# Splitting the last weight tile too, and moving mask lists, stationary halves and weight sums of a perceiver layer

### Which function is being tuned?

```python
# x (2, 128, 2048), ctx_4096 (2, 2048, 2048), weight and mask (2048, 2048), FF = 7168
x = x + matmul(fake_quant(layernorm(x)), fake_quant(ctx_4096))           # stage 1
block_mask = mask.reshape(nb, 32, kb, 32).sum(axis=(1, 3)) > 0
w_masked = weight * repeat(repeat(block_mask, 32, 0), 32, 1)
x = x + einsum('bsk,nk->bsn', layernorm(x), w_masked)                     # stage 2
x = x + (silu(h @ (gate_t * gate_s).T) * (h @ (up_t * up_s).T)) @ (down_t * down_s).T   # h = layernorm(x)
```

### Which lines change?

SPLIT now covers tile 15 as well, which has no fp32 product any more. Tile 14's halves get buffers of their own (in the place of stage 1's tiles), tile 15 takes the buffers of tile 12. TensorE takes batch 0 through tiles 13, 14 and 15 and then batch 1 bank by bank through the same three (before: 14 and 15). From tile 5 on VectorE makes the list of live blocks for two tiles at once, and ScalarE sums a mask three tiles ahead of its weights. Batch 0's part of x is split by VectorE alone, between the last context tiles of stage 1; ScalarE makes the high part of batch 1's only. The first group's sums t1, t2 and t3 are made in two halves with a semaphore for each; t1 moves behind batch 1's normalisation, t2 behind the sum xs4, and the second group's t1 behind c12_add of the first. ScalarE's first SiLU comes one pair of copies later.

```diff
@@ -32,7 +32,7 @@
...
 LATE = 1
-SPLIT = range(2, KT - 1)
+SPLIT = range(2, KT)
 CHUNKS = FT // 4
...
@@ -95,8 +99,8 @@
...
         blk_tot = sb("blk_tot", [P, KT * 2], F32)
-        blk_on_t = sb("blk_on_t", [P, 2, BLK], F32)
-        blk_on = sb("blk_on", [P, NBLK], F32)
+        blk_on_t = sb("blk_on_t", [P, 4, BLK], F32)
+        blk_on = sb("blk_on", [P, 2 * NBLK], F32)
         stats = sb("stats", [P, B, NB * 6], F32)
...
@@ -126,6 +130,13 @@
...
+        def high_of(k):
+            return w_hi_third[:, :] if k == KT - 2 else w_hi[:, 0 if k == KT - 1 else k % 2, :]
+        def low_of(k):
+            return w_lo_third[:, :] if k == KT - 2 else w_lo[:, 0 if k == KT - 1 else k % 2, :]
...
@@ -517,9 +531,9 @@
...
                 if k in SPLIT:
-                    for xs, ws in ((xt_hi, w_hi), (xt_lo, w_hi), (xt_hi, w_lo)):
-                        last = nc.tensor.matmul(out, xs[:, k - SPLIT.start, rows], ws[:, k % 2, cols],
-                                                start=False, stop=False)
+                    for n, (xs, ws) in enumerate(((xt_hi, high_of(k)), (xt_lo, high_of(k)), (xt_hi, low_of(k)))):
+                        last = nc.tensor.matmul(out, xs[:, k - SPLIT.start, rows], ws[:, cols],
+                                                start=False, stop=k == KT - 1 and n == 2)
                     return last
...
@@ -554,15 +568,15 @@
...
             stage2_row_tile(1, 1).then_inc(weight_used, 1)
-            for k in range(2, KT - 2):
+            for k in range(2, KT - 3):
                 for b in range(B):
...
-            stage2_row_tile(KT - 2, 0)
-            stage2_row_tile(KT - 1, 0)
+            for k in range(KT - 3, KT):
+                stage2_row_tile(k, 0)
             for j in range(NB):
-                for k in (KT - 2, KT - 1):
+                for k in range(KT - 3, KT):
                     last = stage2_bank(k, 1, j)
...
@@ -590,21 +604,28 @@
...
             def products_of_sums(n):
-                pe.wait_ge(t1_ready, n + 1)
+                def sum_is_there(half, ready, p):
+                    if n == 0 and p == 0:
+                        pe.wait_ge(half, 1)
+                    else:
+                        pe.wait_ge(ready, n + 1)
                 for p in range(2):
+                    sum_is_there(t1_half, t1_ready, p)
                     if n == 0:
...
                     product(n, p, S1, T1, t_bank[p], True, m5_done)
-                pe.wait_ge(t2_ready, n + 1)
                 for p in range(2):
+                    sum_is_there(t2_half, t2_ready, p)
                     if n == 0:
...
                     product(n, p, S2, T2, q_bank[n % 2][p], False, m6_done)
-                pe.wait_ge(t3_ready, n + 1)
                 for p in range(2):
+                    sum_is_there(t3_half, t3_ready, p)
                     if n == 0:
...
@@ -825,8 +846,8 @@
...
-            def x_high(lo, hi):
-                nc.scalar.activation(xt_hi[:, lo - SPLIT.start:hi - SPLIT.start, :], xt32[:, lo:hi, :],
+            def x_high():
+                nc.scalar.activation(xt_hi[:, :, P:2 * P], xt32[:, SPLIT.start:SPLIT.stop, P:2 * P],
                                      ACT.Copy).then_inc(x_hi_ready, 1)
...
@@ -839,19 +860,27 @@
...
             act.wait_ge(fp32_ready, 8)
-            x_high(SPLIT.start, 8)
+            x_high()
             weights_high(2, 2, True)
...
             mask_sum(4, 1, 0)
-            x_high(8, SPLIT.stop)
-            with act.Fori(1, KT // 4 - 1) as i:
-                for m in range(4):
-                    mask_sum(i * 4 + (m + 1), i + (m + 1) // 4, (m + 1) % 4)
-                    weights_high(i * 4 + m, m, False)
-            for k in range(KT - 4, KT - 1):
-                mask_sum(k + 1, (k + 1) // 4, (k + 1) % 4)
+            mask_sum(5, 1, 1)
+            weights_high(4, 0, False)
+            mask_sum(6, 1, 2)
+            mask_sum(7, 1, 3)
+            for k in range(5, KT - 2):
                 weights_high(k, k % 4, False)
+                if k < KT - 3:
+                    mask_sum(k + 3, (k + 3) // 4, (k + 3) % 4)
+            for k in range(KT - 2, KT):
+                if k == KT - 1:
+                    act.wait_ge(weight_used, KT - 3)
+                for h in range(2):
+                    half = slice(h * D // 2, (h + 1) * D // 2)
+                    act.wait_ge(weight_ready, k * 2 + (NB - 1 + h))
+                    nc.scalar.activation(high_of(k)[:, half], raw[:, 2 * (k % 4) + 1, half],
+                                         ACT.Copy).then_inc(w_hi_ready, 1)
...
@@ -926,9 +955,6 @@
...
                     nc.scalar.activation(m5[:, p, :], t_bank[p][:, :], ACT.Copy).then_inc(m5_part, 1)
-                if n == 1:
-                    for p in range(2):
-                        silu_half(0, 0, p)
                 if last:
...
@@ -936,6 +962,9 @@
...
                     nc.scalar.activation(quad_tile(2, p), q_bank[n % 2][p][:, :], ACT.Copy).then_inc(c12_part, 1)
+                if n == 1:
+                    for p in range(2):
+                        silu_half(0, 0, p)
                 if last:
...
@@ -1180,21 +1209,41 @@
...
             vec.tensor_scalar(us[:, :], us[:, :], fscale, 1.0 / XSCALE, ALU.mult, ALU.mult).then_inc(scale_ready, 1)
-            context(*range(27, CTX_TILES))
-            def blocks_on(k):
-                dve.wait_ge(mask_read, k + 1)
-                vec.tensor_scalar(blk_on_t[:, :, :], blk_tot[:, bass.ds(k * 2, 2)].unsqueeze(2).to_broadcast([P, 2, BLK]),
+            def x_low(b, lo, hi):
+                dve.wait_ge(x_hi_ready, b + 1)
+                rows, parts = slice(b * P, (b + 1) * P), slice(lo - SPLIT.start, hi - SPLIT.start)
+                vec.tensor_tensor(xt_lo[:, parts, rows], xt32[:, lo:hi, rows], xt_hi[:, parts, rows].bitcast(F32),
+                                  ALU.subtract)
+            context(27)
+            dve.wait_ge(fp32_ready, 4)
+            vec.tensor_scalar(xt_hi[:, :, 0:P], xt32[:, SPLIT.start:SPLIT.stop, 0:P], 0.0, None,
+                              ALU.add).then_inc(x_hi_ready, 1)
+            context(28)
+            x_low(0, 2, 6)
+            context(29)
+            x_low(0, 6, 10)
+            context(30)
+            x_low(0, 10, 14)
+            context(31)
+            x_low(0, 14, 16)
+            def blocks_on(k, n, value):
+                dve.wait_ge(mask_read, k + n)
+                vec.tensor_scalar(blk_on_t[:, 0:2 * n, :],
+                                  blk_tot[:, 2 * k:2 * k + 2 * n].unsqueeze(2).to_broadcast([P, 2 * n, BLK]),
                                   0.0, None, ALU.is_gt).then_inc(mask_step, 1)
-                dve.wait_ge(mask_step, k * 2 + 1)
-                vec.transpose(blk_on[:, :], blk_on_t[:, :, :].rearrange("p c n -> p (c n)")).then_inc(mask_step, 1)
-                dve.wait_ge(mask_step, k * 2 + 2)
-            def mask_weights(s, lo, hi):
+                dve.wait_ge(mask_step, value + 1)
+                vec.transpose(blk_on[:, 0:n * NBLK],
+                              blk_on_t[:, 0:2 * n, :].rearrange("p c n -> p (c n)")).then_inc(mask_step, 1)
+                dve.wait_ge(mask_step, value + 2)
+            def mask_weights(s, lo, hi, place=0):
                 w = raw[:, s, :].rearrange("p (n c) -> p n c", c=BLK)[:, lo:hi, :]
-                on = blk_on[:, lo:hi].unsqueeze(2).to_broadcast([P, hi - lo, BLK])
+                on = blk_on[:, place * NBLK + lo:place * NBLK + hi].unsqueeze(2).to_broadcast([P, hi - lo, BLK])
                 vec.tensor_tensor(w, w, on, ALU.mult).then_inc(weight_ready, 1)
...
@@ -1203,18 +1252,14 @@
...
-            def masked_tile(k, round, m, in_halves=False):
-                blocks_on(k)
-                dve.wait_ge(raw_in[2 * m + 1], round * 16 + 16 * (1 + CTX_TILES // RAW))
-                mask_weights(2 * m + 1, 0, NBLK // 2)
-                if in_halves:
+            def masked_tile(k, place=0):
+                m = k % 4
+                dve.wait_ge(raw_in[2 * m + 1], k // 4 * 16 + 16 * (1 + CTX_TILES // RAW))
+                mask_weights(2 * m + 1, 0, NBLK // 2, place)
+                if k == KT - 1:
                     dve.wait_ge(last_half_in, 16)
-                mask_weights(2 * m + 1, NBLK // 2, NBLK)
-            def split_tile(k, round, m):
-                masked_tile(k, round, m)
-                low_tile(k, m)
+                mask_weights(2 * m + 1, NBLK // 2, NBLK, place)
...
@@ -1223,15 +1268,7 @@
...
-            def x_low(n, lo, hi):
-                dve.wait_ge(x_hi_ready, n + 1)
-                parts = slice(lo - SPLIT.start, hi - SPLIT.start)
-                vec.tensor_tensor(xt_lo[:, parts, :], xt32[:, lo:hi, :], xt_hi[:, parts, :].bitcast(F32), ALU.subtract)
-            blocks_on(0)
+            blocks_on(0, 1, 0)
             mask_weights_0(0, 1, 2, 3)
...
@@ -1239,18 +1276,32 @@
...
             normalise_half(3, 1, s12, copied=x1_copied[1])
-            masked_tile(1, 0, 1)
-            masked_tile(2, 0, 2)
```

(67 more changed lines are left out.)

### What did one profiled run look like?

How to read it: one execution, slowest core, us unless ns; L and a number is a source line. 1 busy time by engine, 2 the same in 40 slices (tenths; PEclk the granted TensorE clock), 3 DMA queues, 4 the chain that set the end, 5 groups by cost and what they waited for, 6 DMA issues and landing times.

```text
span 715.0 us, 11583 instructions
## 1 busy us (share of the span) xinstructions
PE 685.7 (96%) x4714; PEld 497.7 (70%) x4714; DVE 554.2 (78%) x644; ACT 297.1 (42%) x409; POOL 114.2 (16%) x177
## 2 busy tenths in 40 slices
PE   1799899999999999999999999999999999999998
PEld 1344446788698888888888888888885444445544
DVE  5997788999899977677767767776789898594337
ACT  4999987878435323333232323232355132100000
POOL 0000000004004212311231132122101111211100
PEclk9999999999999999999999999999999999999999
DMA  8999999999919999999999999998873989999971
GB/s 366 413 420 422 421 424 385 422 420 302 211 32 193 211 211 211 179 166 186 172 165 171 196 162 160 172 195 147 147 146 57 183 163 185 210 184 229 175 145 60
DMA packets 49963, 161.23 MB, mean 225 GB/s; under 512 B 4216, under 2 KB 4472, under 8 KB 41464
## 3 DMA queue, kind: packets, MB, share of 16 engines
q0 software_dynamic: 38528, 88.09, 67.9%
q1 hardware_dynamic: 11376, 72.41, 24.7%
q10 hardware_dynamic: 8, 0.00, 0.0%
HBM read 246.47 MB, written 2.10 MB: 348 GB/s over the span
## 4 chain that ended last, share of the span: by engine, by line
PE 74%; DVE 9%; DMA 8%; ACT 6%; issue 3%; POOL 0%; DVEq 0%; ACTq 0%; SPq 0%; POOLq 0%
PE bank L578 44%; PE bank L659 20%; PE bank L521 8%; ACT q L763 3%; DMA raw<-in_mask_t 2%; DMA raw<-in_ctx 2%; DMA ring<-in_down 1%; PE bank L675 1%; ACT raw L810 1%; DVE conv L1096 1%; DVE raw L1198 1%; DMA ring_odd<-in_up 1%; PE bank L450 1%; PE bank L524 1%; DVE stats L1008 1%
## 5 line engine op out<-in xcount | busy, mean ns | idle before, releaser
L578 PE MATMUL bank<-xc,ring 128*128 128x256 f16 x2016 | 222.4, 273 | 0.0
L578 PEld LDWEIGHTS bank<-xc,ring 128*128 128x128 f16 x2016 | 197.3, 98 | 23.3 <-issue 0.6
L578 PE MATMUL bank<-xc,ring_odd 128*128 128x256 f16 x1024 | 113.9, 273 | 0.3 <-ACT quad L938 0.3
L578 PEld LDWEIGHTS bank<-xc,ring_odd 128*128 128x128 f16 x1024 | 100.1, 98 | 12.1 <-issue 0.5
L763 ACT ACTIVATE q<-raw,small 128x2048 uint8<-128x2048 f32 x32 | 65.7, 2090 | 3.0 <-DMA raw<-in_ctx 2.8
L457 PE MATMUL bank<-conv,xt 128*128 128x512 f16 x256 | 58.0, 379 | 9.1 <-DVE conv L1096 7.3
L414 POOL DMA_DIRECT2D ring<-in_down x56 | 30.8, 552 | 162.5 <-PE bank L659 134.9
L375 POOL DMA_DIRECT2D ring<-in_gate x28 | 20.4, 727 | 219.1 <-ACT raw L810 109.0
L457 PEld LDWEIGHTS bank<-conv,xt 128*128 128x128 f16 (+1 forms) x256 | 24.6, 98 | 42.4 <-issue 11.3
L1096 DVE TENSOR_SCALAR conv<-q,small 128x2048 f16<-128x2048 uint8 x32 | 40.5, 1284 | 11.4 <-ACT q L763 10.9
L659 PE MATMUL bank<-ring,hid_c 128*128 128x512 f16 x208 | 46.2, 379 | 0.0
(11 more groups left out here) (160 smaller groups left out, 959.1 us busy)
## 6 DMA issues: line engine op xcount, KB each, us to landing
raw<-in_ctx SPq DMA_DIRECT2D x32, 1024.0 KB, 17.4
ring<-in_down POOLq DMA_DIRECT2D x56, 512.0 KB, 7.9
raw<-in_mask_t SPq DMA_DIRECT2D x16, 1024.0 KB, 11.9
raw<-in_w_t SPq DMA_DIRECT2D x15, 1024.0 KB, 10.2
ring<-in_gate POOLq DMA_DIRECT2D x28, 512.0 KB, 11.1
ring<-in_up POOLq DMA_DIRECT2D x28, 512.0 KB, 13.8
ring_odd<-in_gate POOLq DMA_DIRECT2D x26, 512.0 KB, 10.9
ring_odd<-in_up POOLq DMA_DIRECT2D x26, 512.0 KB, 12.9
```

Source lines behind the costliest of these rows:

```text
L578: last = nc.tensor.matmul(to[:, g * 2 * P:(g + 1) * 2 * P], w_block(n, x, p)[:, g, k, :], xc[:, c, k, :, :].rearrange("p h r -> p (h r)"), ...
```

### How long did it take before?

| | |
|---|---|
| median of 3 runs | 716.72 us (715.92 to 716.8) |
| the profiled execution | 716.84 us, span 715.0 us |
| granted TensorE clock | 1.0 |
| TensorE busy | 685.7 us (96%) |
| VectorE busy | 554.2 us (78%) |
| ScalarE busy | 297.1 us (42%) |
| GpSimd busy | 114.2 us (16%) |
| DMA | 161.23 MB, mean 225 GB/s |

### What did the forecast say?

TensorE was taken to bound the stretch. Terms -1.4 - 0.8 - 0.3 - 0.3 + 1.2 + 0.5 gave -1.1 us, leaned to -1.5: 715.2 us, range 713.2 to 717.2.

### Faster or slower?

The kernel needs nearly the same time, 0.23% more.

| | before | after |
|---|---|---|
| median | 715.75 us (715.01 to 717.08, 22 runs) | 718.01 us (716.04 to 718.87, 22 runs) |
| ratio | | 1.0023, 95% interval 1.0016 to 1.003 |
| the profiled execution | 716.84 us, span 715.0 us | 718.02 us, span 716.2 us |

The kernel became slower, by 0.23%. The 22 runs after the change fall into two groups by their mean granted TensorE clock: 11 runs at 0.999 or 1.0 have a median of 716.72 us (716.04 to 718.02), 11 at 0.997 or 0.998 one of 718.31 us (718.00 to 718.87). The profiled execution is of the first kind (1.0) and the longest of them, so its trace holds only a part of the difference.

The account below looks back on a forecast made before the run.

Parts of the forecast that it names:

- Splitting tile 15 saves 1.4 us of TensorE: Last weight tile on TensorE: a bank takes 0.69 us as three split records instead of 0.86 as two fp32; 1.4 us saved.
- 0.8 us of idle before batch 0's transposes goes: TensorE, free at 191.1 us, begins batch 0's transposes at 191.90; nine matmuls per bank would cover that 0.8 us of idle.
- TensorE will stall 1.2 us at tile 15, asked for half a tile earlier: TensorE reaches tile 15 for batch 0 at 181.8 us; VectorE's first low half is there near 183.1: 1.2 us added.
- the two-tile lists: Lists of live blocks for two tiles may shorten the tile 15 stall; reason for leaning from -1.1 to -1.5 us.
- The moved sums cost 0.5 us in the second group, and a wait of 0.3 us there for ScalarE's copy shrinks: Second group: VectorE's 2.29 us sum, moved behind the statistics, can add 0.5 us; TensorE's 0.3 us copy wait should shrink.
- A lighter start of batch 1's low halves returns 0.3 us: The lighter start of batch 1's low halves may return 0.3 us.
- strongest way to the other side: ScalarE waits for mask loads, feed-forward loads crowd weight loads, VectorE falls 2.4 us behind: about 718.5 us; slower overall 0.12.

### Why was the prediction wrong?

The forecast was 715.2 us, 1.5 us less than the 716.72 us known then, with a chance of one half for faster and 0.12 for slower; measured were 718.0 us, 2.3 us more than the 715.75 us of the kernel before beside it. The main cause is two gaps in TensorE's work at the last two weight tiles, 0.75 + 2.3 = 3.05 us in the trace, which came because VectorE made the low halves of these tiles too late. At full clock the change costs 1.0 us (716.7 us); the rest comes from runs with a lower TensorE clock beside the gaps, 11 of 22 and, in a later session, four of five. The gaps have three parents, and each was taken away alone: with only mask 15's sum moved behind tile 13's high half on ScalarE the kernel took 715.0 us, with only the feed-forward loads held back 715.6 us, with only TensorE's old order of the last tiles 715.4 us.

Point by point:

- *Splitting tile 15 saves 1.4 us of TensorE.* About right. Its 24 fp32r matmuls (three products of halves for each of eight banks), 0.23 us apart, take 5.54 us where eight fp32 banks of 0.86 us took 6.86: 1.3 us.
- *0.8 us of idle before batch 0's transposes goes.* Mis-sized: it was 0.57 us. The prediction took the transposes to begin at 191.90 us, from a row of the chain with 12 of them; the other four had started at 191.18.
- *TensorE will stall 1.2 us at tile 15, asked for half a tile earlier.* The mechanism was right, and the size nearly, for a VectorE that starts tile 13's low half at 172 us: with mask 15's sum out of the way the wait measured 1.48 us, with the feed-forward loads held back 1.32 us. It did not come out shorter than 1.2 us, for which the prediction had taken off another 0.4 us on account of the two-tile lists. **This is the step that failed:** the estimate looked for what keeps that low half from coming sooner and not for what would make it come later. As changed, it came 1.5 us later (173.78 against 172.25 us), because ScalarE, in order, stood 3.0 us before mask 15's sum with the high half behind it. VectorE has no pause of its own from there to tile 15, so the delay went through undiminished and opened a second gap at tile 14. In place of 1.2 us the two gaps cost 3.27 us, the 0.11 us of refill behind each included.
- *Why mask 15 was late.* Mask sums three tiles on let the first feed-forward load start at 154.0 instead of 160.3 us, in the same stretch as the last mask and weights; mask 15 took 17.5 us to land instead of 11.2. With the feed-forward loads held back to 162.7 us it took 13.2 us. The Trainium skill (DMA: Bandwidth & Descriptors, section "SWDGE vs HWDGE vs iDMA") says that each DMA engine goes round-robin between the queues that the two kinds of issuers feed. These loads are issued by GpSimd and by the sync engine, and the longer landing time, 17.5 against 13.2 us, agrees.
- *The moved sums cost 0.5 us in the second group, and a wait of 0.3 us there for ScalarE's copy shrinks.* Together that is 0.2 us; the stretch took 41.17 instead of 40.63 us, 0.54 us more. The copy's wait went, but 0.6 us of waiting for the sum t3 stand in its place.
- *A lighter start of batch 1's low halves returns 0.3 us.* It returned more: the wait of 0.3 us at tile 4 is gone, and by the starts of the matmuls around it that is 0.6 us.
- *The clock was no term of the sum at all.* Runs of the changed kernel at full granted clock have a median of 716.7 us, 1.0 us over the kernel before; those at 0.997 to 0.998 one of 718.3 us. None of 44 runs with one of the three parents, or the split with its order, taken away fell below 0.999 (the longest wait at these tiles in their traces was 1.48 us), nor did any of 42 runs of the kernel before beside the experiments. With the wait at tile 15 lengthened from 2.14 to 4.25 us all five runs fell to 0.995 to 0.997, they took 721.3 us, and the profile shows the clock at half for some 6.8 us from that gap on. The Trainium skill (TensorE: Matmul & The Clock Gate, section "What's actually happening") says that the clock is gated down when TensorE has been idle and released by activity; the trace with the longer gap agrees, 1.00 before, 0.50 behind it, and 1.00 again after some 6 us of matmuls. What isn't shown is the low stretch in the changed kernel itself: both of its profiles fell in executions at a clock of 1.0. That it is the same stretch is inferred from the runs. An estimate from them fits: 3.6 us at half clock would lower the mean over 717 us to 0.9975, and would cost up to 1.8 us; 1.6 us lie between the two groups.

The terms in the traces at full clock add up: -1.3 (split) - 0.57 (transposes) - 0.6 (tile 4's gap of 0.5 us with the refill behind it) + 3.27 (the two gaps) + 0.54 (second group) = +1.34 us; the two stretches of the traces differ by 0.82 + 0.54 = 1.36 us.

The prediction's strongest way to the other side was ScalarE waiting for mask loads and feed-forward loads crowding the weight loads, with VectorE 2.4 us behind and 718.5 us. That is close to what happened: ScalarE waited 3.0 us for a mask load that the feed-forward loads crowded, and VectorE fell 1.5 us behind. It had only a share in the 0.12 for slower. Its time came near the measured one partly by luck: its own terms give 716.7 - 1.1 + 2.4 = 718.0 us and not 718.5, and without the lower clock, which was no term of it, the kernel takes 716.7 us. What the earlier loads would share the engines with could have been read from the trace of before: the loads moved 421 GB/s from 150 to 160 us, and 363 in the ten us in which the first feed-forward loads ran.

### What carries over to other kernels?

When a change makes an in-order engine look further ahead, each item looked at is a load that must have landed before the older work behind it may go on: check the last ones against when the loads land, above all where an earlier release starts other loads in the same stretch. A delay on TensorE's path can cost more than its length: here two waits, 0.6 and 2.1 us, went with a lower clock in 15 of 27 runs, and these took 1.6 us longer in the first session. So the price of a stall is read from the runs' granted clocks as well as from the trace; both profiles of this kernel showed full clock. Here one line, mask 15's sum put behind tile 13's high half, turns a loss of 0.23% into a gain of 0.12% (0.03 to 0.21%).

### What did the hardware show that was not expected?

Waits of 0.59 and 2.14 us in TensorE's work, with 2.9 us of matmuls between them, went with a lower mean granted clock in some executions of one unchanged program and not in others: 11 of 22, and 4 of 5 in a later session. A single wait of 1.48 us never did so in 11 runs, and one of 4.25 us, behind one of 0.55, did in all 5. Whether the 2.14 us alone would do it was not run.
